# Image 0's z matmuls at the end of the scans, one more tile mixed by VectorE, and new orders in the last stage

## What was changed

Image 0's z is made at the end of the scans' block, into six banks of their own (`EARLY`), and ScalarE's silu reads them first in the last stage; the PSUM of both stages is one tensor for that. TensorE waits there for the scans' last uses of these banks. Image 2's tile 0 goes from the list `ON_PE` to `ON_DVE`, so that VectorE mixes eight tiles and TensorE four. The lists of calls of all engines in the last stage are in new orders.

```diff
+EARLY = ((0, 1, 2), (3, 4, 7))
@@ selective_scans, TensorE
             project_x(0)
             project_dt(0)
             pe.wait_ge(setup, CT + SETUP)
-            rows(pe, head, rest)
+            total, rests = rows(pe, head, rest), pe.snap(rests_added)
+            pe.wait_ge(pre_copied, CT * total + CT)
+            pe.wait_ge(xd_copied, 2 * total + 2)
+            pe.wait_ge(weighed[0], CT * total)
+            pe.wait_ge(rest_added, rests)
+            for half in range(2):
+                for c in range(CT):
+                    for k in range(MT):
+                        pe.matmul(t.banks[:, EARLY[half][c], :], t.w_in0[:, k, DI + c * P:DI + (c + 1) * P],
+                                  t.xz[:, k, half * NX:(half + 1) * NX], start=(k == 0), stop=(k == MT - 1))
@@ gate_mix_and_project
-    ON_DVE = {0: ORDER, 1: ORDER, 2: (1,), LAST: ()}
-    ON_PE = ((2, TEN), (2, 0), (LAST, TEN), (LAST, 0), (LAST, 1))
+    ON_DVE = {0: ORDER, 1: ORDER, 2: (0, 1), LAST: ()}
+    ON_PE = ((2, TEN), (LAST, TEN), (LAST, 0), (LAST, 1))
@@ ScalarE, start of the stage
             load_tables(SILU)
+            silu_z(0, 0, 0, 1, 2)
+            silu_z(0, 1, 0, 1, 2)
             squares(0)
+            normalise_for_z(1)
             squares(1)
@@ TensorE, start of the stage
             mean(0)
             mean(1)
             mean(2)
-            z(0, 0, 0)
             variance(0)
+            z(1, 0, 0)
+            mean(3)
             variance(1)
-            mean(3)
-            z(0, 0, 1, 2)
+            z(1, 0, 1)
             shift_of_beta()
-            z(0, 1, 0, 1)
             variance(2)
-            z(0, 1, 2)
             project_gate(0, 0)
+            z(1, 0, 2)
             variance(3)
-            z(1, 0, 0, 1)
             project_gate(0, 1)
-            z(1, 0, 2)
-            z(1, 1, 0)
+            z(1, 1, 0, 1)
             mean(4)
+            z(1, 1, 2)
+            project_gate(1, 0)
             group_means(0)
...
@@ TensorE, end of the stage
+            turn_to_pixels(3, 1, 0, 0, 1)
+            turn_to_pixels(3, 1, 1, 0, 1)
+            mix_along(3, 1, 0)
+            mix_along(3, 1, 1)
             mean(12)
-            turn_to_pixels(3, 1, 0, 0, 1)
-            turn_to_pixels(3, 1, 1, 0)
+            mean(13)
             project_final(2, 0)
             variance(12)
-            turn_to_pixels(3, 1, 1, 1)
-            mix_along(3, 1, 0)
-            mean(13)
-            mix_along(3, 1, 1)
-            project_final(2, 1)
             mean(14)
             mean(15)
+            project_final(2, 1)
             variance(13)
@@ VectorE, end of the stage
+            residual_final(10)
+            convolve(3, 1, 8, 8)
             ema_backward(2, 0, 1)
-            mix_rows(2, 1)
-            residual_final(10)
+            ema_backward(2, 1, 0)
+            mix_rows(2, 0, 1)
+            mix_columns(2, 0)
             ema_backward(2, 1, 1)
-            add_along_h(3, TEN)
             mix_columns(2, 1)
-            convolve(3, 1, 5, 8)
             residual_final(11)
+            add_along_h(3, 1)
             centre(12)
-            add_along_h(3, 0)
+            centre(13)
             residual_final(12)
-            centre(13)
-            add_along_h(3, 1)
             centre(14)
```

More of the change, by code:

```diff
@@ L774, in rest @@
                 add_up(last_job)
+                pe.reg_alu(rests_added, rests_added, NDIR, ALU.add)
+            rests_added = pe.alloc_register("rests_added")
+            pe.reg_mov(rests_added, 1)
             project_x(0)
@@ L1224, in silu_z @@
                 for c in tiles:
+                    if j == 0:
+                        act.activation(gate[:, half, c, :], t.banks[:, EARLY[half][c], :], ACT.Silu).then_inc(early_read, 1)
+                        continue
                     item = z_at(j, half, c)
@@ L1307, in _ @@
             load_tables(SILU)
-            silu_z(1, 0, 0, 1)
+            silu_z(1, 1, 0, 1)
             group_sums(0)
-            silu_z(1, 0, 2)
-            silu_z(1, 1, 0)
+            squares(4)
+            silu_z(1, 1, 2)
+            normalise_for_z(2)
             group_squares(0)
-            squares(4)
-            normalise_for_z(2)
             load_tables(EXP_AND_LN)
+            reciprocal_std(4)
             group_rstds(0)
@@ L1319, in _ @@
             load_tables(SILU)
[L1320 to L1324, removed]
+            silu_z(2, 0, 0)
             pad_half(0, 0, 0)
+            group_sums(1)
             pad_half(0, 0, 1)
             first_tap(0, 0)
-            squares(7)
             pad_half(0, TEN, 0)
-            group_sums(1)
+            load_tables(EXP_AND_LN)
+            reciprocal_std(5)
             pad_half(0, TEN, 1)
             pad_half(0, 1, 0)
-            reciprocal_std(6)
+            squares(6)
             pad_half(0, 1, 1)
             first_tap(0, 1)
+            squares(7)
             exchange(0, 0)
@@ L1338, in _ @@
             finish_conv(0, 1)
+            reciprocal_std(6)
+            load_tables(SILU)
+            silu_z(2, 0, 1, 2)
+            load_tables(EXP_AND_LN)
+            reciprocal_std(7)
+            load_tables(SILU)
+            silu_z(2, 1, 0, 1)
             exchange(0, 1)
-            load_tables(SILU)
-            silu_z(2, 0, 0, 1)
+            silu_z(2, 1, 2)
+            normalise_for_z(3)
             group_squares(1)
-            silu_z(2, 0, 2)
-            silu_z(2, 1, 0)
+            silu_z(3, 0, 0)
             load_tables(EXP_AND_LN)
             group_rstds(1)
+            load_tables(SILU)
+            silu_z(3, 0, 1, 2)
             normalise_for_local(1)
[L1348 to L1353, removed]
+            silu_z(3, 1, 0, 1)
             pad_half(1, 0, 0)
+            group_sums(2)
             pad_half(1, 0, 1)
@@ L1358, in _ @@
             pad_half(1, TEN, 1)
-            group_sums(2)
+            pad_half(1, 1, 0)
+            exchange(1, 0)
             finish_conv(1, 0)
[L1361 to L1365, removed]
             pad_half(1, 1, 1)
             first_tap(1, 1)
+            finish_conv(1, 1)
+            silu_z(3, 1, 2)
+            group_squares(2)
             load_tables(EXP_AND_LN)
@@ L1375, in _ @@
             first_tap(2, 0)
-            exchange(1, 1)
             pad_half(2, TEN, 0)
             pad_half(2, TEN, 1)
+            group_sums(3)
             pad_half(2, 1, 0)
+            exchange(2, 0)
             finish_conv(2, 0)
@@ L1397, in _ @@
             pad_half(3, TEN, 1)
-            copy_by_pixel(2, 0, 0, 0)
-            squares(9)
+            squares(8)
+            exchange(2, 1)
+            reciprocal_std(8)
             finish_conv(3, 0)
+            finish_conv(3, 1)
             pad_half(3, 1, 0)
@@ L1403, in _ @@
             first_tap(3, 1)
[L1404 to L1409, removed]
-            exchange(3, 0)
[L1411 to L1418, removed]
+            copy_by_pixel(3, TEN, 0, 0, 1)
+            copy_by_pixel(3, TEN, 1, 0)
+            copy_along_w(3, TEN)
+            copy_by_pixel(3, TEN, 1, 1)
+            squares(9)
+            exchange(3, 0)
             copy_by_pixel(3, 0, 0, 0, 1)
             copy_by_pixel(3, 0, 1, 0)
+            squares(10)
+            copy_by_pixel(3, 0, 1, 1)
+            reciprocal_std(9)
             copy_along_w(3, 0)
-            copy_by_pixel(3, 0, 1, 1)
+            squares(11)
+            reciprocal_std(10)
+            reciprocal_std(11)
             exchange(3, 1)
             copy_by_pixel(3, 1, 0, 0, 1)
+            copy_by_pixel(3, 1, 1, 0, 1)
+            copy_along_w(3, 1)
             squares(12)
-            copy_by_pixel(3, 1, 1, 0)
+            squares(13)
             reciprocal_std(12)
-            copy_by_pixel(3, 1, 1, 1)
-            copy_along_w(3, 1)
-            squares(13)
             squares(14)
@@ L1448, in mean @@
                     pe.wait_ge(centred, CT * n)
+                    if n == 2:
+                        pe.wait_ge(early_read, 1)
                     if n == 4:
@@ L1457, in variance @@
                         pe.wait_ge(ring_read, len(RING))
+                    if n < 2:
+                        pe.wait_ge(early_read, n + 3)
                     for k in range(CT):
@@ L1462, in variance @@
                     pe.wait_ge(sum_square_done, 2 * (n - 2) + 2)
+                    if n == 2:
+                        pe.wait_ge(early_read, 2)
                     after(pe, log_done, n if n > 2 else 0)
@@ L1470, in z @@
                     item = z_at(j, half, c)
+                    if item == 0:
+                        pe.wait_ge(early_read, 2 * CT - 1)
+                    elif item == 1:
+                        pe.wait_ge(centred, 2 * CT)
                     after(pe, ring_read, item - 1)
@@ L1604, in _ @@
             mean(4)
+            z(1, 1, 2)
+            project_gate(1, 0)
             group_means(0)
-            z(1, 1, 1)
             mean(5)
-            z(1, 1, 2)
+            variance(4)
+            z(2, 0, 0)
```

(198 more changed lines are left out.)

80 lines of the change are left out of this document (32 added, 48 removed), and 3 rows, old and new, of the table BANKS.

## The program it belongs to

```python
# layer 0 (xc: projected, convolved, silu)
y = y1 + y2 + y3 + y4                          # scans along rows, columns, and both reversed
y = (y - mu) * rsqrt(var + 1e-05) * gamma + beta
x = x + (y * silu(z)) @ W_out                  # z = (gn(x) @ W_in)[..., 384:]
# layer 1
local = depthwise_conv3x3(gn(x) @ W_in1 + b_in1)
# ema: s = 0.6 * s + 0.4 * x_t
mixed = 0.25 * (ema_lr + ema_rl + ema_tb + ema_bt) + local
x = x + layernorm(mixed) @ W_out1 + b_out1
```

## The kernel as it stood

| | us |
|---|---|
| median of 3 runs (lowest to highest) | 630.81 (628.39 to 631.09) |
| the profiled execution's own time | 628.81 |
| its span | 626.9 |
| TensorE busy, whole span | 525.8 (84%) |
| VectorE busy | 518.3 (83%) |
| ScalarE busy | 341.1 (54%) |
| GpSimd busy | 156.9 (25%) |
| chain that ended last: TensorE / VectorE | 25% / 22% of the span |

### Its profile

How to read it: one execution, slowest core, us unless ns; L and a number is a source line. 1 busy time by engine, 2 the same in 40 slices (tenths; PEclk the granted TensorE clock), 3 DMA queues, 4 the chain that set the end, 5 groups by cost and what they waited for, 6 DMA issues and landing times.

```text
span 626.9 us, 5075 instructions
## 1 busy us (share of the span) xinstructions
PE 525.8 (84%) x1464; PEld 262.0 (42%) x1464; DVE 518.3 (83%) x524; ACT 341.1 (54%) x512; POOL 156.9 (25%) x126
## 2 busy tenths in 40 slices
PE   6999999347479977437998899899999789778996
PEld 5444444223247743313443343344444444555542
DVE  2999999759796759997565799999899999999443
ACT  3446534366956706584869665833571843632440
POOL 6000000202486712025615320000620033215210
PEclk8999999766575556568998899999999999997999
DMA  9200000000000000008000000000000000010103
GB/s 243 70 1 0 1 1 0 0 0 1 1 1 0 0 5 0 1 0 202 0 1 1 0 0 1 1 0 0 2 1 0 2 0 0 1 50 1 50 9 93
DMA packets 3749, 11.52 MB, mean 18 GB/s; under 512 B 412, under 2 KB 808, under 8 KB 3720
## 3 DMA queue, kind: packets, MB, share of 16 engines
q1 hardware_dynamic: 2960, 9.87, 5.9%
q10 hardware_dynamic: 760, 1.30, 0.8%
HBM read 8.02 MB, written 3.15 MB: 18 GB/s over the span
## 4 chain that ended last, share of the span: by engine, by line
PE 25%; DVE 22%; issue 4%; ACT 3%; DVEq 0%; ACTq 0%
DVE y L1747 11%; PE t_out_ps L1482 8%; PE t_ring L1473 5%; PE t_conv_ps L1542 2%; PE t_ring L1531 2%; DVE t_ema_h L1753 2%; DVE t_ema_w L1753 2%; PE t_conv_ps L1445 2%; PE t_conv_ps L1582 1%; DVE y L1715 1%; PE t_mean_ps L1451 1%; DVE u L1828 1%; PE t_conv_ps L1503 1%; PE t_out_ps L1460 1%; DVE y L1723 1%
## 5 line engine op out<-in xcount | busy, mean ns | idle before, releaser
L1747 DVE SCALAR_TENSOR_TENSOR y<-t_pad,inner_params,y 128x1024 f32<-128x1024 f32 x64 | 92.6, 1452 | 1.6
L1482 PE MATMUL t_out_ps<-y,inner_params 128*96 128x512 f32 x180 | 81.7, 604 | 2.9 <-DVE y L1731 1.8
L265 DVE SCALAR_TENSOR_TENSOR u<-c_pad,inner_params,u 128x1024 f32<-128x1024 f32 x64 | 82.2, 1284 | 2.2
L1542 PE MATMUL t_conv_ps<-t_pad,t_diag 128*128 128x512 f32 x144 | 62.6, 592 | 0.0
L1100 POOL TENSOR_TENSOR t_sum_y<-y 128x512 f32<-128x512 f32 x12 | 21.3, 1774 | 160.5 <-DVE y L1811 137.4
L196 PE MATMUL c_conv<-c_ten_pad,c_diag 128*128 128x512 f32 x128 | 55.9, 593 | 0.0
L1482 PEld LDWEIGHTS t_out_ps<-y,inner_params 128*96 128x96 f32 x180 | 29.4, 166 | 49.9 <-issue 47.4
L1531 PE MATMUL t_ring<-t_xn,model_params 96*128 96x512 f32 x96 | 44.5, 609 | 3.6 <-ACT t_pad L1238 2.2
L1473 PE MATMUL t_ring<-xz,model_params 96*128 96x512 f32 x96 | 43.7, 596 | 3.5 <-ACT t_gate L1228 3.5
L185 PE MATMUL c_ring<-xn,model_params 96*128 96x512 f32 x96 | 44.8, 625 | 0.9 <-ACT xn L382 0.9
L550 POOL TENSOR_TENSOR ssm_drive<-ssm_drive,ssm_dtu 128x528 f32<-128x528 f32 (+1 forms) x15 | 38.4, 2561 | 25.7 <-DVE ssm_drive L905 25.7
(11 more groups left out here) (191 smaller groups left out, 1029.2 us busy)
## 6 DMA issues: line engine op xcount, KB each, us to landing
u<-in_x SPq DMA_DIRECT2D x4, 768.0 KB, 9.8
xn<-in_x SPq DMA_DIRECT2D x3, 768.0 KB, 15.3
out<-u SPq DMA_DIRECT2D x3, 768.0 KB, 4.3
inner_params<-in_inner_params SPq DMA_DIRECT2D x1, 769.0 KB, 8.5
out<-u SPq DMA_DIRECT2D x2, 384.0 KB, 3.0
model_params<-in_model_params ACTq DMA_DIRECT2D x2, 288.0 KB, 8.2
xn<-in_x ACTq DMA_DIRECT2D x1, 384.0 KB, 5.3
xn<-in_x SPq DMA_DIRECT2D x1, 384.0 KB, 4.8
```

What stands on the lines that cost most here:

```text
L265: dve.scalar_tensor_tensor(out, window, t.conv_w0[:, c, k:k + 1], out, ALU.mult, ALU.add).then_inc(taps_done[c], 1)
L1482: last = pe.matmul(place[:, m, :], w[:, k, m * MP:(m + 1) * MP], part(b, half, k), start=(k == 0), stop=(k == CT - 1))
L1542: last = pe.matmul(conv_ps[:, half, :, :], diag[:, k, :], pad[TEN][:, half * ROWS + di:(half + 1) * ROWS + di, dj:dj + WW], start=(k == 0) ...
L1747: dve.scalar_tensor_tensor(here, window, t.conv_w1[:, c, k:k + 1], here, ALU.mult, ALU.add).then_inc(taps_done[c], 1)
```

## Measured

Run time went up by 3.5%.

| | before | after |
|---|---|---|
| median, us | 629.91 (5 runs) | 652.15 (5 runs, 649.16 to 653.09) |
| ratio to before | | 1.0354, 95% interval 1.0332 to 1.0376 |
| profiled execution, its span | 628.81, 626.9 | 649.16, 647.3 |
| VectorE's first tap of the last stage starts | 360.23 | 356.17 |
| its last tap (tap 8 of image 3's second half) ends | 576.15 | 587.03 |

The change made the kernel 22 us slower. The spans are told apart by two marks that both kernels have, VectorE's first and last tap (one tap is one multiply-and-add of the 3 x 3 convolution): -4.1 us up to the first, +14.9 us between the two (230.9 against 215.9 us), +9.5 us behind the last. The sum is the 20.4 us between the spans.

A forecast was written before the change was run, and what follows sets the result against it. The last stage was taken as TensorE's early (300 to 350 us) and VectorE's in the long middle (350 to 580 us). Terms -6 (early part), -1 (before the last tap) and +1 (end) gave about -6 us: 625.5 us, range 618 to 634 us.

The forecast's parts named there:

- the term for the stretch from VectorE's first tap to its last: Last stage before the last tap: VectorE's work changes by only about -1 us, as image 2's backward scans move behind it.
- the added VectorE work was said to fill time in which VectorE waits today: Behind the last tap: 13 us of scans and mixing fill VectorE's waiting time; last tap to end 52 us against 51.
- the added work: Mixing tile (2, 0) on VectorE: four scans of 2.28 us and two additions, less one, about 10 us.
- image 2's sums start late: Behind the last tap: image 2's late sums make last tap to end 52 us against 51, +1 in the sum.
- The start of the last stage: Early part, up to VectorE's first tap: 11 plus 2 less 6, about 6 us earlier.
- 11 us of z taken out of the stage: Image 0's z moves into the 11 us in which TensorE stands idle before the last stage.
- 2 us for the clock: Last stage's start: TensorE enters at full clock, which gives 2 us back; twelve matmuls took 7.55 us there.
- 6 us of late entry: Border before the last stage: z ends near 289 us, so engines enter some 6 us after today's 283.3 us.
- TensorE's relief: Last stage, tile (2, 0) moved to VectorE: TensorE loses a fifth of 21.5 us, and its transposes.
- The way to the slower side that was named: Entry 6 us late, statistics behind project_gate(1, 0), late image 2 chain adding 5 us: 636 us; slower by over 0.5%: 0.17.

## Review

### Why the prediction was wrong

Forecast were 625.5 us, 5 us below the 630.81 us of the kernel before; measured were 652.15 us, 22 us slower (ratio 1.0354, interval 1.0332 to 1.0376). Two things made it slower, each shown by a run.

**The main cause, 12 us, was not seen at all: a shared count that the new order turned into a wait on the wrong event.** TensorE's convolution of image 3 waits until the additions of the tile have raised a semaphore three times. VectorE raises it both when it adds a tile that it mixed itself and when it adds one that TensorE mixed, and only the latter frees the convolution's PSUM banks. The old list had image 1's own addition first; the new one has it 17 us behind the bank-freeing one. TensorE stood 14.4 us with its banks free, and VectorE then 12.9 us behind TensorE. With a separate count, no order changed, the kernel took 640.24 us; with the shared count and image 1's two additions put back ahead, 640.75 us. Both orders of VectorE's list stood in the full diff. In the forecast's sum this belongs to the term for the stretch from VectorE's first tap to its last: it counted VectorE's own work there, -1 us, and new waits at nothing. The stretch grew by 14.9 us, with the separate count by 5.2 us. (A tap is one multiply-and-add of the 3 x 3 convolution in the last stage.)

**The second cause, 10 us, is the step that failed in the sum: the added VectorE work was said to fill time in which VectorE waits today.** The forecast had the added work itself nearly right at 10 us; the profile shows 14.0 us more busy time, as some instructions also took longer. It put 13 us of image 2's scans and mixing behind the last tap of the convolution and set them against VectorE's idle time there, 52 us to the end against 51. From last tap to end it took 60.3 us, with a separate count 62.4. That idle time was real, 28 us before, but VectorE waits in it for the closing means and projections of images 2 and 3, which TensorE does in a fixed order, image 2's first, and image 2's cannot start before image 2 is mixed. The forecast even said that image 2's sums start late, and priced it at 1 us. The wait moved along with the work: with the separate count VectorE was busy 11.4 us longer behind the last tap and still idle for 28 us. With the separate count and the mixing ahead of the last taps that part was 50.1 us, but the last tap came 14.9 us later, 644.55 us in all, so it is not the place of the mixing alone. With the separate count and the four scans of the added tile cut to 32 of 1024 columns, the kernel took 630.18 us, 10.1 us less for some 9 us of scans: 7.2 us less between first and last tap, where three of the four run, and 3 us less behind it. The added scans lay wholly on the path.

**Work before the last tap, forecast as -1 us:** from first to last tap it was 221.1 us with a separate count against 215.9 before, 5.2 us more, of which 4.5 us were VectorE's busy time. An estimate from the numbers of instructions in the two traces, at the lengths that they have alone, gives some 2 us more work in place of 1 us less. The rest is that they took longer: 30 scans took 73.3 us, before 28 took 64.0 us. Six of them took 3.1 to 3.3 us each, with an addition of GpSimd running beside them, before it was one. The 64 taps took 5.3 us less (87.3 against 92.6 us).

**The start of the last stage, forecast as 6 us earlier:** the first tap came 4.1 us earlier in the profile, of which 1.0 us lies in the scans ahead of it. The forecast's pieces, 11 us of z taken out of the stage, 2 us for the clock and 6 us of late entry, give 7 and were carried as 6. Each was nearly right (image 0's z ran until 289 us, the entry was 6 us late, TensorE's first twelve matmuls took 5.39 and not 7.55 us), but they do not make the gain. With the separate count and z made inside the stage, the first tap started at the same time within 0.6 us and the kernel took 640.62 against 640.24 us. So z at the scans' end brought nothing at the first tap; the 3 to 4 us belong to the rest of the new order at the stage's start. Which part of it was not isolated.

**TensorE's relief, a fifth of 21.5 us and the transposes:** it came, and nothing shows that it was worth anything. Between first and last tap TensorE was busy 192.8 of 221.1 us with the separate count, before 196.3 of 215.9 us, while VectorE had 4 to 5 us of idle time in both. No run isolates it.

The way to the slower side that was named, 636 us by an early part that gains nothing and 5 us of stalls of image 2's late chain, had the place of the second cause and half its size; it had nothing of the first.

Together: 11.9 us by the count and 10.1 us by the added scans are the whole slowdown, as without both the kernel is within 0.3% of the kernel before (ratio 1.0013, 0.9997 to 1.0029). What else the change did nearly cancels out (0.7 us between the medians of these runs): in the profile of that last kernel, against the kernel before, the first tap came 4.2 us earlier, the stretch between the taps was 2.0 us shorter and the part behind them 8.6 us longer. How these three split by cause was not isolated.

### What to carry to other kernels

When a list of instructions is reordered, go through every semaphore that two different kinds of work raise: a wait for a number is a wait for whatever comes in that place now, and here it grew from nothing to 14 us. Do not move work onto the engine that is busy 98% of the long middle stretch because it idles at the end; first look whether what it idles for can start before the moved work is done. Relief of the other engine is worth only what its work holds up on the path.

### What the runs showed of the hardware

VectorE's scans and GpSimd's additions took longer where they ran at the same time. With a separate count for the additions, the timeline has:

```profile
543.17 1.27 POOL L1114 TENSOR_TENSOR t_sum_y<-y 128x512 f32<-128x512 f32 x1
543.52 3.07 DVE L1775 TENSOR_TENSOR_SCAN t_ema_w<-u,t_ema_w 128x1024 f32<-128x1024 f32 x1
544.52 3.13 POOL L1116 TENSOR_TENSOR t_sum_y<-t_sum_y,y 128x512 f32<-128x512 f32 x1
546.51 6.51 DVE L1775 TENSOR_TENSOR_SCAN t_ema_h<-u 128x1024 f32<-128x1024 f32 x2
547.61 3.26 POOL L1122 TENSOR_TENSOR t_sum_square<-t_square 128x512 f32<-128x512 f32 x1
```

A scan that takes 2.28 us alone takes 3.07 us here, two of them 6.51 us, and an addition of GpSimd goes from 1.27 to 3.13 us. The Trainium skill, page "SBUF — State Buffer", section "Terms", says that VectorE and GpSimd arbitrate for a shared port pair that is "held for the full instruction"; the lengths here agree with one waiting for the other, which is then recorded as busy time.

TensorE's 14.4 us of idle time had a price beyond itself: the 36 matmuls behind it took 17.07 us, and 15.62 us where they followed without a gap. The window of its first 4.5 us in the kernel after (clock third from the end of the line) against the rest:

```profile
531.50:536.00 4.50, 4.45 (x7) 1.99 (x8) 4.50 (x3) 0.00 (x0) 0.71 (x1) 0.68 0.00 0
536.00:548.60 12.60, 12.60 (x31) 5.61 (x30) 4.57 (x3) 1.54 (x2) 5.78 (x2) 1.00 0.00 0
```

The granted clock is 0.68 on the mean of the first stretch, part of it at the 1.2 GHz level, and 2.4 GHz behind it.

Image 0's z held the last stage's entry back by 7 us and moved nothing: against z made inside the stage, the first tap came at the same time within 0.6 us, as TensorE had 10.46 us of z less to do behind the border between the stages.
